# Subtractions of 256 instead of 1024 columns on GpSimd in a kernel of attention and mixture layer

### What is the reference?

```
h = layernorm(x) * (1 + ca) + sa              # x (4, 1024, 1024); sa..gb from silu(c) @ wmod
q, k, v = h @ Wq.T, h @ Wk.T, h @ Wv.T        # 16 heads of 64
attn = softmax(causal(q @ k.T) / 8)
x = x + ga * ((attn @ v) @ Wo.T + bo)
h = layernorm(x) * (1 + cb) + sb
top2 = top_k(h @ gate_w.T + gate_b, 2)        # 8 experts of rank 16
x = x + gb * (h @ W.T + b + sum over top2 of softmax gate * lora_B @ (lora_A @ h))
```

### Which lines change?

Each subtraction of 128 x 1024 for W_lo (21 of them) and for Wo_lo (8) becomes four instructions of 128 x 256 that follow each other on GpSimd. Only the last of the four raises the semaphore. Nothing else is changed.

```diff
+SPLIT_TILES = 2
...
                 pool.wait_ge(whi_done, n + 1)
-                pool.tensor_tensor(out=W[1][:, part, :, :], in0=W_in[:, n % 2, :, :],
-                                   in1=W[0][:, part, :, :].bitcast(F32), op=ALU.subtract).then_inc(w_ready, 1)
+                for k in range(0, KT, SPLIT_TILES):
+                    ks = slice(k, k + SPLIT_TILES)
+                    last = pool.tensor_tensor(out=W[1][:, part, ks, :], in0=W_in[:, n % 2, ks, :],
+                                              in1=W[0][:, part, ks, :].bitcast(F32), op=ALU.subtract)
+                last.then_inc(w_ready, 1)
...
             for k in range(KT):
                 pool.wait_ge(wo_hi, k + 1)
-                pool.tensor_tensor(out=Wo_lo[:, k, :], in0=Wo_in[:, k, :], in1=Wo_hi[:, k, :].bitcast(F32),
-                                   op=ALU.subtract).then_inc(wo_lo, 1)
+                for c in range(0, E, SPLIT_TILES * P):
+                    cs = slice(c, c + SPLIT_TILES * P)
+                    last = pool.tensor_tensor(out=Wo_lo[:, k, cs], in0=Wo_in[:, k, cs], in1=Wo_hi[:, k, cs].bitcast(F32),
+                                              op=ALU.subtract)
+                last.then_inc(wo_lo, 1)
```

### What does the profiler show before the change?

The page is one execution under the profiler, slowest core; times in us unless marked ns, Lnnn a source line. Parts: engine busy times, 40 slices in busy tenths (PEclk is TensorE's granted clock), DMA queues, the critical chain, the costliest instruction groups (busy, mean ns, idle before and its releaser), DMA issues. The chain is left out here.

```text
span 556.1 us, 7404 instructions; the slowest of 8 cores (551.5 to 556.1 us)
## 1 busy us (share of the span) xinstructions
PE 500.7 (90%) x2680; PEld 421.4 (76%) x2680; DVE 406.8 (73%) x724; ACT 272.6 (49%) x507; POOL 106.5 (19%) x60
## 2 busy tenths in 40 slices
PE   0577798999999999999998899999998999979995
PEld 0455576888877887888786788888875877879995
DVE  4899637866974887686598678577788777795754
ACT  1555664564654664556474355555439526212320
POOL 1034542101301111110030111101007900001110
PEclk9979987999999999999999999999998999979998
DMA  7996034522342250151333608220945041000011
GB/s 208 325 338 225 1 100 128 157 71 77 104 124 77 75 152 20 57 174 54 115 116 95 182 26 221 84 75 1 308 146 210 6 167 38 1 1 39 1 55 58
DMA packets 16291, 61.33 MB, mean 110 GB/s; under 512 B 2304, under 2 KB 2688, under 8 KB 15232
## 3 DMA queue, kind: packets, MB, share of 16 engines
q1 hardware_dynamic: 16256, 60.87, 34.5%
HBM read 54.57 MB, written 2.10 MB: 102 GB/s over the span
## 5 line engine op out<-in xcount | busy, mean ns | idle before, releaser
L615 PE MATMUL psX<-hT_hi,W_hi 128*128 128x512 f32 x280 | 115.0, 411 | 0.0
L615 PE MATMUL psX<-hT_lo,W_hi 128*128 128x512 f32 x280 | 110.7, 395 | 0.0
L615 PE MATMUL psX<-hT_hi,W_lo 128*128 128x512 f32 x280 | 110.5, 395 | 0.0
L517 POOL TENSOR_TENSOR W_lo<-W_in,W_hi 128x1024 fp32r<-128x1024 f32 x21 | 50.8, 2420 | 255.3 <-ACT W_hi L904 255.3
L830 ACT ACTIVATE PT_hi<-psT 128x512 fp32r<-128x512 f32 (+1 forms) x96 | 47.1, 525 | 57.9 <-PE psT L583 57.4
L615 PEld LDWEIGHTS psX<-hT_hi,W_lo 128*128 128x128 f32 x280 | 53.1, 190 | 11.4
L1019 DVE TENSOR_SCALAR Pb<-Pb,rinv 128x256 f32<-128x256 f32 (+1 forms) x64 | 61.3, 958 | 0.3
L615 PEld LDWEIGHTS psX<-hT_lo,W_hi 128*128 128x128 f32 x280 | 53.3, 190 | 9.1
L615 PEld LDWEIGHTS psX<-hT_hi,W_hi 128*128 128x128 f32 x280 | 53.3, 190 | 8.9
L1027 DVE TENSOR_TENSOR PT_lo<-psT,PT_hi 128x512 fp32r<-128x512 f32 (+1 forms) x96 | 54.2, 592 | 3.3 <-ACT PT_hi L830 3.2
L583 PE MATMUL psT<-identf,Pb 128*128 128x128 f32 x320 | 47.7, 278 | 6.9 <-DVE PT_lo L1027 4.2
(11 more groups left out here) (266 smaller groups left out, 1023.1 us busy)
## 6 DMA issues: line engine op xcount, KB each, us to landing
late_w<-in_wlate SPq DMA_DIRECT2D x32, 512.0 KB, 5.0
W_in<-in_wqkv SPq DMA_DIRECT2D x23, 512.0 KB, 4.2
early_w<-in_wearly SPq DMA_DIRECT2D x16, 512.0 KB, 18.8
Ww_in<-in_w SPq DMA_DIRECT2D x4, 1160.0 KB, 8.4
xn<-in_x SPq DMA_DIRECT2D x8, 512.0 KB, 13.9
Qx<-Qs SPq DMA_DIRECT2D x16, 256.0 KB, 3.8
Wo_in<-in_wo SPq DMA_DIRECT2D x4, 1024.0 KB, 11.3
xt<-in_x SPq DMA_DIRECT2D x4, 512.0 KB, 5.8
```

Of the source, the lines that this page charges most:

```text
L517: pool.tensor_tensor(out=W[1][:, part, :, :], in0=W_in[:, n % 2, :, :], in1=W[0][:, part, :, :].bitcast(F32), op=ALU.subtract).then_inc(w_ ...
L615: last = pe.matmul(out, weight, moving, start=i == 0, stop=i == ZMM - 1)
```

### How long did it take before?

| | |
|---|---|
| median of 3 runs | 556.34 us (555.89 to 558.34) |
| profiled execution, its slowest core | span 556.1 us (cores: 551.5 to 556.1) |
| TensorE (PE) busy | 500.7 us, 90% |
| VectorE (DVE) busy | 406.8 us, 73% |
| ScalarE (ACT) busy | 272.6 us, 49% |
| GpSimd (POOL) busy | 106.5 us, 19%, in 60 instructions |
| L517, GpSimd, W_lo, 128x1024 | 21 instructions, 50.8 us, mean 2420 ns |
| L1019, VectorE, normalises Pb, 256 to 1024 columns | 64 instructions, 61.3 us, mean 958 ns |
| TensorE's mean granted clock, slowest core | 0.969 |

### What happened to the run time?

The edit hardly moved the run time (+0.26%).

The kernel after takes 558.39 us (median of 21 runs), the kernel before in the same comparison 556.93 us (median of 21 runs): ratio 1.0026, 95% interval 1.0017 to 1.0035. It is slower, by about 1.5 us, and outside the range that was forecast. (Some executions run with four of the cores at a lower clock, such as one of 606.68 us here; ratios and mean spans leave these out.)

A forecast was written before the change was run, and what follows sets the result against it. The prediction took TensorE to set the pace where the change acts. From 556.3 us it credited 0.4 us and took 0.1 us off for later low parts: 556.0 us, range 554.2 to 557.3 us.

The forecast's parts named there:

- A long GpSimd subtraction holds VectorE's normalisation until it ends, and pieces shorten the hold: Normalisations of Pb: 256-column pieces limit a hold to about 0.6 us, so 14 to 16 us of VectorE's excess should go.
- The excess of 22 us: VectorE's 64 normalisations of Pb: mean 958 ns against median 609 ns, 64 x 0.35 = 22 us in all.
- Little of this is on TensorE's path in the pairs: From 90 to 420 us TensorE works through projection matmuls during holds, waiting for PT_lo only 3.8 and 2.9 us.
- Three more starts per tile cost 0.3 us, 9 us in all: GpSimd's 29 tiles: three added starts at an estimated 0.1 us each, 9 us over the kernel, where it is mostly idle.
- 0.4 us are gained around 420 us and 0.1 us lost to later low parts: Output projection's first weights and regained cover: 0.4 us credited; later low parts: 0.1 us taken off; 556.0 us results.
- The strongest way to the other side: TensorE's small gaps hide held work; about 3.3 of 6.7 us PT_lo waits go, 553.0 us; faster by over 0.5%: 0.11.

### Why was the prediction wrong?

The main cause of the outcome: the output projection's eight low-part tiles, in 32 pieces, take GpSimd 24.30 us instead of 20.67 us. They push its next work, two whole subtractions of 896 columns for the low part of the context, from 440.78-444.98 us to 444.42-448.92 us, onto a VectorE normalisation of 1024 columns at 447.02 us that had been free. (In the kernel before they held the one ahead of it, of 768 columns, for 1.35 instead of 0.60 us, while TensorE still had matmuls to do.) The normalisation at 447.02 us takes 2.46 us instead of 0.75 us, and TensorE, which runs out of work there (it idles 0.84 us, and then 0.66 us more than before), starts the next phase 1.69 us later. Delaying those two subtractions in the kernel before, with nothing in pieces, cost as much: ratio 1.0032 (1.0014 to 1.0050), with that normalisation at 2.23 us.

- *A long GpSimd subtraction holds VectorE's normalisation until it ends, and pieces shorten the hold.* Right in kind, and sized too low: one went from 2.67 to 1.01 us, and all 64 from 61.3 to 41.6 us, 19.7 us less, where 14 to 16 us was forecast. The excess of 22 us came from one median over four widths. With the durations of undisturbed ones (0.33, 0.48, 0.60 and 0.75 us, sixteen of each) it is about 27 us, an estimate. Of the 19.7 us VectorE kept 14.0 us (busy 406.8 and 392.8 us), as its other instructions grew (the multiply-and-add on the weights that are loaded late by 4.6 us). The Trainium skill, page "SBUF — State Buffer", section "Who interferes with whom", says that GpSimd contends for a shared pair of ports with a VectorE instruction in a mode that uses two ports, and with one that has two inputs in SBUF (the engines' on-chip memory) when GpSimd reads SBUF, and that whoever issues first keeps the pair for its whole instruction. By that rule such a normalisation under a GpSimd instruction of 2.38 us waits for its end; the trace agrees (the normalisation ended 0.56 us after it).
- *Little of this is on TensorE's path in the pairs.* Right. From 90 to 420 us its waits for low parts of the probabilities are 3.8 and 2.9 us before and after, and with only the pairs' weights in pieces the ratio is 1.0006 (0.9989 to 1.0023).
- *Three more starts per tile cost 0.3 us, 9 us in all, on an engine that is idle most of the time.* This is the step that failed, twice. The size: 0.1 us a start had no row behind it. Four pieces with VectorE out of the way take 2.83 us where one took 2.39 us, 0.15 us a start; VectorE's instructions slip in between pieces; and GpSimd's busy time grew by 27.2 us (106.5 to 133.7 us), not 9 us. The output weights' tiles grew by 3.63 / 8 = 0.45 us each. And the place: idle most of the time is an average over the kernel. In the 25 us from 420 us on, GpSimd worked without a gap in the kernel before, so all of the growth was handed on to what stood behind it, a path that the forecast gave no price. Even the forecast 8 x 0.3 = 2.4 us would have moved the end of the two subtractions from 444.98 to 447.4 us, past the 447.03 us at which the normalisation began. The hold would then have added some 0.2 to 0.5 us instead of 1.7 us, an estimate from the 0.56 us by which a held normalisation outlasts GpSimd's instruction and the 0.3 us by which the two subtractions themselves grew. By this estimate the missing path gives the sign, and the wrong size most of the amount.
- *0.4 us are gained around 420 us and 0.1 us lost to later low parts, 556.0 us in all.* Both terms were guesses on the wrong place. The first gave nothing: the two executions are level at 420.2 us, and TensorE waits 1.24 us for a low part of V a little later in both. The second should have been a loss of 1.7 us, by a hold of the normalisation whose results TensorE waits for. Of the distance between 556.0 us and the measured 558.39 us, 0.6 us is the kernel before itself, 556.93 us in this comparison and 556.34 us when the forecast was made; the change was +1.5 us where -0.3 us was forecast.
- *The strongest way to the other side was a clearly faster kernel, 553.0 us.* No run showed it. The way that should have been priced was the one above.

What stays open is one whole-kernel time. With all pieces kept and the two subtractions put behind VectorE's long work, TensorE's stretch from the first matmul on the output weights to the next phase was back at 41 us on seven of eight cores (42.65 us with the change), and the mean span of the eight cores was that of before (553.82 against 553.81 us), but the slowest core's time stayed at 1.0030 (1.0011 to 1.0049). The traced slowest core had a granted clock of 0.97 over the 330 us of the pairs, against 0.98 to 1.00 on the slowest cores of the other kernels' traces, but over all counted runs the mean clock was that of before (0.969 and 0.970). So the cause of that time is not shown.

### What carries over to other kernels?

A shorter instruction on a shared resource holds others for less, but the work as a whole gets longer, by the starts and by what the others now slip in between. Look for the stretch where the engine has no gap, add the growth there, and see what its next long instruction then meets: here 3.6 us of growth met one normalisation, and pieces of 512 columns, with less growth, met nothing. And an engine's holds are worth removing only where its reader waits: 19.7 us of them went, and with the pairs' weights alone in pieces the time did not move (ratio 1.0006, 0.9989 to 1.0023).

### What did the runs show of the hardware that was not expected?

- With GpSimd's work in pieces VectorE gets in between them, and GpSimd takes longer as a whole: a tile of 2.39 us became 2.83 us with VectorE out of the way, one of 2.38 us became 4.27 us where it was busy, and one that had taken 3.08 us took 4.94 us. Two subtractions of 896 columns went from 4.50 to 7.78 us in eight pieces.
- Two whole GpSimd instructions in a row can hold VectorE through both: once, on one core of eight in the trace with only the output weights in pieces, a normalisation of 768 columns (0.60 us alone) took 4.95 us. On the other seven cores it got in ahead of them (0.81 to 0.89 us). It began 0.39 us ahead of the first of the two there, and 0.36 to 0.43 us ahead on the other seven, so this distance does not decide who gets in first; what does is not shown. That core's stretch was 1.9 us longer than the others', part of it at a lower granted clock.
- VectorE's instructions with two tensors in SBUF as inputs grow too when GpSimd works in pieces: the multiply-and-add on the weights that are loaded late rose from a median of 1276 to 1422 ns with the change, and two additions of the bias to the residual tiles (xt) from 2.35 to 3.21 us where GpSimd's context subtractions were in pieces as well.
